# The second layer's bias in the last stage of a graph network: a float32r product of two rows in place of a bf16 product of three

## The chip, the cores and the metric

The kernel runs on one core of a Trainium2 chip. The metric is the device time of one execution in microseconds; before the change the median of three runs is 3501.94 us (3500.21 to 3508.02).

## What is computed

Two graph layers over 50,000 nodes of 256 features and 25,000 edges, each followed by a residual sum and a layer norm. The first is a graph attention layer of eight heads, the second a graph convolution. Cut to the second layer, where the change is:

```
x1   = layernorm(x + gat(x, edges))                 # 50000 x 256
w    = sigmoid(silu(edge_attr @ W1 + b1) @ W2 + b2) # one weight per edge
norm = dinv[row] * ew * dinv[col]                   # self loops included
out  = segment_sum((x1 @ Wc)[row] * norm, col) + bc
y    = layernorm(x1 + out)
```

`bc` is a row of 256 float32 values that is added to every node's row.

## The kernel before, in words

The program runs in five stages, one behind the other. Each stage has its own block with one instruction stream per engine, written out by hand; a helper (`pipeline`, line 41, or `blocks`, line 979) runs a list of steps with lags over the units of a stage, so the order of the work on each engine is the order of the steps in that list. Engines wait for each other by semaphores only.

1. Edge scores, 49 blocks of 512 edges (lines 211 to 393): gathers of both end rows, their difference, transposes on TensorE, and small products. One of them, line 355, multiplies the edge attributes by `W1`: its weights have three rows (the three attributes) and 128 columns, all in float32, and it follows the transposes of line 350. A float32 product is issued in two passes, each with a weight load and a product of its own.
2. Softmax over the edges of a node, degrees, and the preparation of the weights (lines 480 to 691). Here GpSimd splits `bc` into parts (lines 544 to 548), and SyncE copies the parts into the rows of `bc_parts` (lines 499 to 502), one partition each. GpSimd then waits for ScalarE's copy of the means (line 550) and prepares `cwo`, `out_bias` and `w_lo`.
3. The products of the edge differences with the eight heads in float32r, in a split into high and low parts (lines 736 to 919).
4. The first layer's residual, its projection and both norms, 392 tiles of 128 nodes (lines 1023 to 1271). The products of lines 1104 to 1106 and 1126 to 1128 are float32r, 128 rows by 128 columns of weights, 258 or 256 columns streamed; the transposes of lines 1093 and 1115 are float32. A shorter stage behind it (lines 1295 to 1396) scales the edge rows of the second layer and sums them up.
5. The last stage (lines 1430 to 1569), again 392 tiles of 128 nodes. GpSimd gathers the summed edge rows (line 1458), DVE mixes them with the node's own row (line 1535), TensorE transposes the mix (line 1471, two transposes), ScalarE copies it out of PSUM (line 1502), TensorE multiplies it by `wc` (line 1479, two float32 products, so four passes) and adds the bias (line 1481), DVE adds the residual (line 1543), then come the norm's statistics and ScalarE's scaling (line 1516), and SyncE stores the rows.

On TensorE one tile of the last stage is, in this order: two transposes of a tile two ahead, four passes over `wc`, one product for the bias. The bias product accumulates in the same PSUM bank as the passes ahead of it: its weights are ones (`ones3`, three rows by 128 columns), and its streamed operand is `bc_parts`, three rows by 256 columns in bf16, whose sum is `bc`. So a product of three rows stands between products of 128 rows, 392 times. DVE waits for it by `e_o`.

Of the kernel before, what the change touches and what calls it, by code (L numbers as in the profile page):

```python
# [6 lines left out]
FP32 = mybir.dt.float32  # L7
FP32R = mybir.dt.float32r
BF16 = mybir.dt.bfloat16
# [70 lines left out]
def build(nc, x, edge_index_cols, edge_dst_cols, edge_next_cols, dst_runs, edge_attr_t,  # L80
# [13 lines left out]
    with ctx:  # L94
        def sb(name, shape, dt=FP32, stack=ctx):
            return stack.enter_context(nc.sbuf_tensor(name, shape, dt))
# [23 lines left out]
        wc = sb("wc", [P, A, D])  # L120
        bgat = sb("bgat", [P, D + 1])
        out_bias = sb("out_bias", [P, D])
        bc_parts = sb("bc_parts", [3, D], BF16)
        ones3 = sb("ones3", [3, P], BF16)
        v_diff = sb("v_diff", [P, A, 2 * H])
        v_dst = sb("v_dst", [P, A, 2 * H])
        w1_sb = sb("w1_sb", [3, P])
# [48 lines left out]
        with ExitStack() as ph:  # L176
# [34 lines left out]
            with nc.Block() as block:  # L211
                @block.gpsimd
                def _(pool):
                    nc.gpsimd.memset(ident[:, :], 0.0).then_inc(s_const, 1)
                    nc.gpsimd.memset(one[:, :], 1.0).then_inc(s_const, 1)
                    nc.gpsimd.memset(eps_col[:, :], EPS).then_inc(s_const, 1)
                    nc.gpsimd.memset(ones3[:, :], 1.0).then_inc(s_const, 1)
                    hold(pool, s_const, 4, pool_gate)
                    nc.gpsimd.affine_select(out=ident[:, :], in_=ident[:, :], compare_op=ALU.not_equal, fill=1.0,
                                            base=0, pattern=[[-1, P]], channel_multiplier=1).then_inc(s_const, 1)  # L220
                    hold(pool, s_idx, 16, pool_gate)

                    def gather(b, s, q):

                        hold(pool, a_diff, b + 1 - SL, pool_gate)
                        hold(pool, a_xps, b + 1 - SL, pool_gate)
                        hold(pool, a_idx, b + 1, pool_gate)
                        for t in range(TB):
                            for rows, c in ((xs, t), (xd, TB + t)):
                                nc.gpsimd.indirect_dma_start(  # L230
                                    out=rows[:, s, t, :], out_offset=None, in_=x[:, :],
                                    in_offset=bass.IndirectOffsetOnAxis(ap=idx[:, s, c:c + 1], axis=0),
                                    bounds_check=N - 1, oob_is_err=False).then_inc(a_rows[s], 16)
                    pipeline(pool, EB, SL, SL, [(0, gather)])
                    nc.gpsimd.iota(edge_ids[:, :], pattern=[[P, ET]], base=0, channel_multiplier=1)
# [197 lines left out]
        with s_ph as ph:  # L433
# [30 lines left out]
            nxt_c = sb("nxt_c", [P, ET], I32, stack=ph)  # L464
            more = sb("more", [P, ET], FP32, stack=ph)
            bc_one = sb("bc_one", [1, D], stack=ph)
            bc_rest = sb("bc_rest", [1, D], stack=ph)
            bc_16 = sb("bc_16", [1, 3, D], BF16, stack=ph)
            GRP = [(j, min(4, CT - j)) for j in range(0, CT, 4)]
            w_loads = [  # L470
                (bias_bc[:, :], bias_gat.rearrange("h d -> (h d)").partition_broadcast(P)),
# [8 lines left out]
            with nc.Block() as block:  # L480
                @block.sync
                def _(sp):
                    hold(sp, s_zeroed, 2, sp_gate)
                    sp.dma_start(s_self[0:SP_ROWS, :], scores[0:H, :].rearrange("h (k c) -> (h k) c", k=K)).then_inc(s_score_load, 16)
                    sp.dma_start(s_edge[0:SP_ROWS, :], scores[H:2 * H, :].rearrange("h (k c) -> (h k) c", k=K)).then_inc(s_score_load, 16)
                    sp.dma_start(wpre[:, :], edge_pre.rearrange("o (p c) -> (o p) c", p=P)).then_inc(s_pre_load, 16)
                    for to, of in w_loads:
                        sp.dma_start(to, of).then_inc(s_wts, 16)
                    hold(sp, s_noedge, 1, sp_gate)
                    sp.dma_start(last_of.rearrange("(p c) o -> p (c o)", p=80), none_yet[:, :]).then_inc(s_nostore, 16)  # L490
                    hold(sp, s_same_in, 1, sp_gate)
                    sp.dma_start(same_row, same_bf[:, :]).then_inc(s_same_out, 16)
                    hold(sp, s_sig, 1, sp_gate)
                    sp.dma_start(edge_w, wpre[:, :]).then_inc(s_wstore, 16)
                    hold(sp, s_wstore, 16, sp_gate)
                    hold(sp, s_exp, 2, sp_gate)
                    sp.dma_start(s_edge[SP_ROWS:RP, :], edge_w.rearrange("p c -> (p c)").rearrange("(k c) -> k c", k=K)
                                 ).then_inc(s_wload, 16)
                    hold(sp, s_bc, 1, sp_gate)
                    for i in range(3):  # L500
                        sp.dma_start(bc_parts[i:i + 1, :], bc_16[:, i, :]).then_inc(s_bc_put, 16)
                    hold(sp, s_bc_put, 48, sp_gate)
                    hold(sp, s_same_out, 16, sp_gate)
                    hold(sp, s_nostore, 16, sp_gate)

                @block.gpsimd
                def _(pool):
                    done = [0]

                    def link(ins):  # L510

                        done[0] += 1
                        ins.then_inc(s_pool, 1)
                        pool.wait_ge(s_pool, done[0])

                    nc.gpsimd.memset(s_self[:, :], 0.0).then_inc(s_zeroed, 1)
                    nc.gpsimd.memset(none_yet[:, :], BIG).then_inc(s_noedge, 1)
                    link(nc.gpsimd.memset(ones[:, :], 1.0))
                    link(nc.gpsimd.memset(mean_m[:, :], 1.0 / D))
                    pool.wait_ge(s_wts, 16 * len(w_loads))  # L520

                    for h in range(H):
                        wh = w_sb[:, :, h * D:(h + 1) * D]
                        bh = bias_bc[:, h * D:(h + 1) * D]
                        g = gate_bc[:, h:h + 1]
                        if h == 0:
                            link(nc.gpsimd.tensor_scalar(m1[:, :, 0:D], wh, g, None, ALU.mult))
                            link(nc.gpsimd.tensor_scalar(bgat[:, 0:D], bh, g, None, ALU.mult))
                        else:
                            link(nc.gpsimd.tensor_scalar(head_w[:, :, :], wh, g, None, ALU.mult))  # L530
                            link(nc.gpsimd.tensor_tensor(m1[:, :, 0:D], m1[:, :, 0:D], head_w[:, :, :], ALU.add))
                            link(nc.gpsimd.tensor_scalar(head_b[:, :], bh, g, None, ALU.mult))
                            link(nc.gpsimd.tensor_tensor(bgat[:, 0:D], bgat[:, 0:D], head_b[:, :], ALU.add))
                    for a in range(A):
                        link(nc.gpsimd.tensor_tensor(m1[:, a, a * P:(a + 1) * P], m1[:, a, a * P:(a + 1) * P],
                                                     ident[:, :], ALU.add))

                    pool.wait_ge(s_wot_sb, 1)
                    for a in range(A):
                        link(nc.gpsimd.tensor_scalar(wg[:, a, :], wot[:, a, :], gam[:, a:a + 1], None, ALU.mult))  # L540
                        link(nc.gpsimd.tensor_scalar(bet_bc[:, a, :], ones[:, :], bet[:, a:a + 1], None, ALU.mult))
                    pool.sem_inc(s_wg, 1)

                    link(nc.gpsimd.tensor_copy(bc_16[:, 0, :], bc_one[:, :]))
                    link(nc.gpsimd.tensor_tensor(bc_rest[:, :], bc_one[:, :], bc_16[:, 0, :], ALU.subtract))
                    link(nc.gpsimd.tensor_copy(bc_16[:, 1, :], bc_rest[:, :]))
                    link(nc.gpsimd.tensor_tensor(bc_rest[:, :], bc_rest[:, :], bc_16[:, 1, :], ALU.subtract))
                    nc.gpsimd.tensor_copy(bc_16[:, 2, :], bc_rest[:, :]).then_inc(s_bc, 1)

                    pool.wait_ge(s_mean_sb, 1)  # L550
                    for a in range(A):
                        link(nc.gpsimd.tensor_tensor(cwo[:, a, :], wg[:, a, :], means[:, 0, :], ALU.subtract))
                    link(nc.gpsimd.tensor_tensor(out_bias[:, :], bo_row[:, :], means[:, 1, :], ALU.add))
                    pool.wait_ge(s_hi, 1)
                    link(nc.gpsimd.tensor_tensor(w_lo[:, :, :], w_sb[:, :, :], w_hi[:, :, :].bitcast(FP32), ALU.subtract))
# [860 lines left out]
        with ExitStack() as ph:  # L1416
# [13 lines left out]
            with nc.Block() as block:  # L1430
# [35 lines left out]
                def _(pe):  # L1466
# [8 lines left out]
                    def project(g, r, q):  # L1475
# [2 lines left out]
                        for a in range(A):  # L1478
                            nc.tensor.matmul(bank[2 + r % 4][:, 0:D], rt[:, r % 4, a, :], wc[:, a, :], start=a == 0, stop=False)  # L1479

                        last = nc.tensor.matmul(bank[2 + r % 4][:, 0:D], ones3[:, :], bc_parts[:, :], start=False, stop=True)  # L1481
                        last.then_inc(e_o, 1)
                    pipeline(pe, NT, U, 2, [(0, transpose), (2, project)])

# [127 lines left out]
```

## Time and profile before

| | |
|---|---|
| three runs, median (lowest, highest) | 3501.94 us (3500.21, 3508.02) |
| the profiled execution, its own time | 3508.72 us |
| its span, first to last instruction | 3506.9 us |
| TensorE's granted clock, mean of the span | 0.93 |
| last stage, first gather to end | about 2927 to 3507 us |
| busy in the span: TensorE, DVE, ScalarE, GpSimd | 88%, 73%, 49%, 63% |

All durations of the prediction are from the one profiled execution. In its rows PE is TensorE's products and PEld its weight loads; a load lies beside the product ahead of it where it can. DVE is VectorE, ACT ScalarE, POOL GpSimd, SP SyncE. Starts and durations in the timeline are microseconds with two decimals; `x4` behind a row means that four instructions were merged into it, and `[0.33 <-issue]` that the engine sat idle for 0.33 us before it and that nothing the trace shows released it. A shape such as `3*128 3x256` is three rows by 128 columns of weights and three rows by 256 columns streamed. The trace writes f32 for float32r operands of TensorE too. A product's end is modelled by the profiler: it includes the way through the array, so that products that follow each other overlap in the timeline.

### The profile page before, as it was taken

The numbers are of one execution on the slowest core, as the hardware profiler recorded it, in microseconds if no ns is written. First come the engines' busy times: TensorE is split into PE (matmuls) and PEld (weight loads), VectorE is DVE, ScalarE is ACT, GpSimd is POOL, SyncE is SP. The second block draws the span as 40 slices with busy tenths as digits, with TensorE's granted clock in tenths as the row PEclk, the third lists the DMA queues.
The fourth block names the chain that finished last, engine by engine and source line by source line (L and its number), as shares of the span: only waits on it lengthen the run. The fifth ranks groups of instructions, "written<-read, shape, count | busy, mean of one in ns | idle before, by whom it ended". The sixth has DMA issues, their size and how long they took to land. (4 is left out here: it accounts for less than half of the span.)

```text
span 3506.9 us, 68639 instructions
## 1 busy us (share of the span) xinstructions
PE 3075.1 (88%) x16716; PEld 2391.3 (68%) x16716; DVE 2575.8 (73%) x6371; ACT 1726.4 (49%) x3945; POOL 2209.8 (63%) x2174
## 2 busy tenths in 40 slices
PE   4888783499999999999987999999994557999998
PEld 1333331388888888888877999999994554666665
DVE  4332335768777777777777999999994556888887
ACT  1222222122222222222226999999994555777777
POOL 7777775634334433433437888888876776777774
PEclk8988886699999999999998999999996768999999
DMA  5444442011111111111114555555546886776776
GB/s 158 157 156 154 151 157 77 27 35 43 54 53 52 44 54 53 46 51 53 54 41 123 166 162 159 163 167 162 159 137 187 230 231 175 221 217 215 221 218 194
DMA packets 266414, 453.89 MB, mean 129 GB/s; under 512 B 57704, under 2 KB 182602, under 8 KB 265974
## 3 DMA queue, kind: packets, MB, share of 16 engines
q1 hardware_dynamic: 193934, 334.36, 29.2%
q0 software_dynamic: 72128, 118.90, 13.5%
q8 instruction: 20, 0.33, 0.0%
q14 instruction: 36, 0.29, 0.0%
q10 hardware_dynamic: 296, 0.00, 0.0%
HBM read 332.66 MB, written 183.59 MB: 147 GB/s over the span
## 5 line engine op out<-in xcount | busy, mean ns | idle before, releaser
L834 DVE SCALAR_TENSOR_TENSOR acc<-bank,beta_cols_sb,acc 128x256 f32<-128x256 f32 x1176 | 506.1, 477 | 265.9 <-PE bank L897 262.5
L895 PE MATMUL bank<-w_hi,hi 128*128 128x512 f32 x1568 | 614.9, 392 | 15.6 <-POOL lo L766 15.6
L896 PE MATMUL bank<-w_lo,hi 128*128 128x512 f32 x1568 | 610.9, 390 | 0.0
L897 PE MATMUL bank<-w_hi,lo 128*128 128x512 f32 x1568 | 610.8, 390 | 0.0
L1458 POOL DMA_INDIRECT gin_e<-gcn_tab,lidx_e x392 | 402.4, 1027 | 157.1 <-issue 136.1
L766 POOL TENSOR_TENSOR lo<-dt,hi 128x1024 fp32r<-128x1024 f32 x49 | 117.2, 2393 | 593.6 <-ACT hi L800 580.5
L807 ACT ACTIVATE acc<-bank,beta_cols_sb 128x256 f32<-128x256 f32 x392 | 164.8, 474 | 655.6 <-PE bank L897 641.6
L1063 POOL DMA_INDIRECT gin<-gat_tab,lidx x392 | 396.6, 1012 | 108.3 <-issue 101.4
L1479 PE MATMUL bank<-wc,rt_e 128*128 128x256 f32 x1568 | 404.3, 380 | 0.0
L895 PEld LDWEIGHTS bank<-w_hi,hi 128*128 128x128 f32 x1568 | 294.8, 188 | 75.4 <-issue 15.8
L897 PEld LDWEIGHTS bank<-w_hi,lo 128*128 128x128 f32 x1568 | 294.8, 188 | 61.4
L896 PEld LDWEIGHTS bank<-w_lo,hi 128*128 128x128 f32 x1568 | 295.0, 188 | 59.6
L316 DVE TENSOR_TENSOR df<-xs,xd 128x1024 f32<-128x1024 f32 x49 | 60.0, 1224 | 324.6 <-DMA xd<-in_x,idx 324.6
L1479 PEld LDWEIGHTS bank<-wc,rt_e 128*128 128x128 f32 x1568 | 267.9, 191 | 20.5
L1104 PE MATMUL bank<-m_hi,xt_hi 128*128 128x258 f32 x784 | 259.0, 330 | 3.0 <-DVE res L1219 3.0
L1126 PE MATMUL bank<-cwo_hi,rt_hi 128*128 128x256 f32 x784 | 253.5, 323 | 1.0 <-DVE y L1241 1.0
L776 POOL DMA_INDIRECT last_of<-note x196 | 194.1, 990 | 88.3 <-issue 46.7
L1186 ACT ACTIVATE xo<-y,shift,rstd 128x256 f32<-128x256 f32 x392 | 231.2, 593 | 31.4 <-DVE shift L1265 31.3
L230 POOL DMA_INDIRECT xd<-in_x,idx x196 | 207.4, 1058 | 59.7 <-issue 59.4
L230 POOL DMA_INDIRECT xs<-in_x,idx x196 | 201.5, 1028 | 68.5 <-issue 58.2
L1302 POOL DMA_INDIRECT xr<-x_tab,idx_d x196 | 195.8, 999 | 72.5 <-issue 56.1
L1071 POOL TENSOR_TENSOR xb<-xin,out_bias 128x1024 f32<-128x1024 f32 x98 | 235.8, 2406 | 2.1
(228 smaller groups left out, 8022.8 us busy)
## 6 DMA issues: line engine op xcount, KB each, us to landing
x_tab<-xo SPq DMA_DIRECT2D x98, 520.0 KB, 4.6
xin<-in_x SPq DMA_DIRECT2D x98, 512.0 KB
x1in<-x_tab SPq DMA_DIRECT2D x98, 512.0 KB
out_x<-xo_e SPq DMA_DIRECT2D x98, 512.0 KB, 2.8
gat_tab<-grow SPq DMA_DIRECT2D x49, 520.0 KB, 3.7
gcn_tab<-trow SPq DMA_DIRECT2D x49, 520.0 KB
diff_t<-d_t SPq DMA_DIRECT2D x49, 512.0 KB, 3.2
dt<-diff_t SPq DMA_DIRECT2D x49, 512.0 KB, 4.1
```

The lines of the kernel that those rows point to most:

```text
L230: nc.gpsimd.indirect_dma_start(out=rows[:, s, t, :], out_offset=None, in_=x[:, :], in_offset=bass.IndirectOffsetOnAxis(ap=idx[:, s, c:c + ...
L834: nc.vector.scalar_tensor_tensor(acc[:, t % 2, h, :], bank[n][:, h * D:(h + 1) * D], beta_cols_sb[:, 2 * n + h, bass.ds(u, 1)], acc[:, t % ...
L895: nc.tensor.matmul(bank[n][:, :], hi[:, s, a, e], w_hi[:, a, w], start=a == 0, stop=False)
L896: nc.tensor.matmul(bank[n][:, :], hi[:, s, a, e], w_lo[:, a, w], start=False, stop=False)
L897: last = nc.tensor.matmul(bank[n][:, :], lo[:, s, a, e], w_hi[:, a, w], start=False, stop=a == A - 1)
L1063: nc.gpsimd.indirect_dma_start(out=gin[:, s, t, :], out_offset=None, in_=gat_tab[:, :], in_offset=bass.IndirectOffsetOnAxis(ap=lidx[:, s, ...
L1071: nc.gpsimd.tensor_tensor(xb[:, s, :, :], xin[:, s, :, :], out_bias[:, :].unsqueeze(1).to_broadcast([P, TB, D]), ALU.add).then_inc(c_xb, 1)
L1104: nc.tensor.matmul(to, xt_hi[:, r % XT, a, :], m1_hi[:, a, :], start=a == 0, stop=False)
L1126: nc.tensor.matmul(to, rt_hi[:, r % RT, a, :], cwo_hi[:, a, :], start=a == 0, stop=False)
L1186: nc.scalar.activation(xo[:, s, t, 0:D], y[:, s, t, :], ACT.Identity, bias=shift[:, s, t:t + 1], scale=rstd2[:, s, t:t + 1]).then_inc(c_fi ...
L1458: nc.gpsimd.indirect_dma_start(out=gin[:, s, t, :], out_offset=None, in_=gcn_tab[:, :], in_offset=bass.IndirectOffsetOnAxis(ap=lidx[:, s, ...
L1479: nc.tensor.matmul(bank[2 + r % 4][:, 0:D], rt[:, r % 4, a, :], wc[:, a, :], start=a == 0, stop=False)
```

## The change

`bc` is split in two parts in place of three. The first is `bc` rounded to float32r, the second the difference, rounded in its turn. `bc_parts` and the ones become two rows of float32r; the ones are written as float32 and copied to float32r by GpSimd. SyncE makes two transfers in place of three. The bias product of the last stage multiplies two rows of float32r in place of three of bf16. On TensorE the instructions keep their number and order; GpSimd has two fewer, SyncE one transfer fewer.

```diff
-        bc_parts = sb("bc_parts", [3, D], BF16)
-        ones3 = sb("ones3", [3, P], BF16)
+        bc_parts = sb("bc_parts", [2, D], FP32R)
+        ones2_f = sb("ones2_f", [2, P])
+        ones2 = sb("ones2", [2, P], FP32R)
...
-                    nc.gpsimd.memset(ones3[:, :], 1.0).then_inc(s_const, 1)
+                    nc.gpsimd.memset(ones2_f[:, :], 1.0).then_inc(s_const, 1)
...
-            bc_rest = sb("bc_rest", [1, D], stack=ph)
-            bc_16 = sb("bc_16", [1, 3, D], BF16, stack=ph)
+            bc_pair = sb("bc_pair", [1, 2, D], FP32R, stack=ph)
...
-                    for i in range(3):
-                        sp.dma_start(bc_parts[i:i + 1, :], bc_16[:, i, :]).then_inc(s_bc_put, 16)
-                    hold(sp, s_bc_put, 48, sp_gate)
+                    for i in range(2):
+                        sp.dma_start(bc_parts[i:i + 1, :].bitcast(FP32), bc_pair[:, i, :].bitcast(FP32)).then_inc(s_bc_put, 16)
+                    hold(sp, s_bc_put, 32, sp_gate)
...
-                    link(nc.gpsimd.tensor_copy(bc_16[:, 0, :], bc_one[:, :]))
-                    link(nc.gpsimd.tensor_tensor(bc_rest[:, :], bc_one[:, :], bc_16[:, 0, :], ALU.subtract))
-                    link(nc.gpsimd.tensor_copy(bc_16[:, 1, :], bc_rest[:, :]))
-                    link(nc.gpsimd.tensor_tensor(bc_rest[:, :], bc_rest[:, :], bc_16[:, 1, :], ALU.subtract))
-                    nc.gpsimd.tensor_copy(bc_16[:, 2, :], bc_rest[:, :]).then_inc(s_bc, 1)
+                    link(nc.gpsimd.tensor_copy(ones2[:, :], ones2_f[:, :]))
+                    link(nc.gpsimd.tensor_copy(bc_pair[:, 0, :], bc_one[:, :]))
+                    nc.gpsimd.tensor_tensor(bc_pair[:, 1, :], bc_one[:, :], bc_pair[:, 0, :].bitcast(FP32), ALU.subtract
+                                            ).then_inc(s_bc, 1)
...
-                        last = nc.tensor.matmul(bank[2 + r % 4][:, 0:D], ones3[:, :], bc_parts[:, :], start=False, stop=True)
+                        last = nc.tensor.matmul(bank[2 + r % 4][:, 0:D], ones2[:, :], bc_parts[:, :], start=False, stop=True)
```

## Rows read from the trace of the kernel before

**Rows 1.** The page's chain that ended last: shares of the span, by engine and line.

```profile
PE 16%; issue 0%; ACT 0%; POOL 0%; DMA 0%; DVE 0%; ACTq 0%; POOLq 0%
PE bank L1479 10%; PE bank L1471 4%; PE bank L1481 2%; POOL gin_e L1458 0%; DMA gin_e<-gcn_tab,lidx_e 0%; ACT xo_e L1516 0%; ACT gin_e L1488 0%; POOL fill_e L1450 0%; DVE st_e L1547 0%; DVE mix L1535 0%; ACTq L1430 0%; DVE y_e L1543 0%; POOLq L1458 0%; ACT rstd_e L1509 0%; DVE mv_e L1553 0%
```

**Rows 2.** Busy time of each engine in two stretches of the last stage.

```profile
core 0: us, PE busy (x) PEld busy (x) DVE busy (x) ACT busy (x) POOL busy (x), PEclk, DMA share, GB/s
...
2960.00:3200.00 240.00, 240.00 (x1165) 156.32 (x1163) 212.74 (x791) 187.66 (x417) 174.06 (x170) 1.00 0.72 219
3200.00:3494.00 294.00, 294.00 (x1427) 191.75 (x1427) 260.06 (x962) 229.73 (x510) 198.77 (x194) 1.00 0.70 213
```

**Rows 3.** Line 1481, the bias product: ns min/median/max, idle before it, who waited.

```profile
L1481 PEld LDWEIGHTS bank<-bc_parts,ones x392: 90/90/91, 2932.1 to 3497.2; 3*128 3x128 bf16 x196
L1481 PE MATMUL bank<-bc_parts,ones x392: 277/278/278, 2932.1 to 3497.2; 3*128 3x256 bf16 x196
...
  issue: 130.1, 392
...
  DVE y_e L1543: 35.0, 152
```

**Rows 4.** Timeline of one tile on TensorE, last stage: start us, us, engine line.

```profile
3100.30 0.28 PE L1481 MATMUL bank<-bc_parts,ones 3*128 3x256 bf16 x1
...
3100.78 1.03 PE L1479 MATMUL bank<-wc,rt_e 128*128 128x256 f32 x4
...
3101.43 0.38 PE L1479 MATMUL bank<-wc,rt_e 128*128 128x256 f32 x1
3101.74 0.28 PE L1481 MATMUL bank<-bc_parts,ones 3*128 3x256 bf16 x1
...
3101.74 0.09 PEld L1481 LDWEIGHTS bank<-bc_parts,ones 3*128 3x128 bf16 x1 [0.33 <-issue]
3101.95 0.14 PEld L1471 LDWEIGHTS bank<-ident,mix 128*128 128x128 f32 x1
```

**Rows 5.** Timeline of float32r products of 128 rows in the fourth stage.

```profile
2301.30 0.39 PE L1104 MATMUL bank<-m_hi,xt_hi 128*128 128x258 f32 x1
2301.53 0.28 PE L1105 MATMUL bank<-m_lo,xt_hi 128*128 128x258 f32 x1
...
2301.30 0.19 PEld L1104 LDWEIGHTS bank<-m_hi,xt_hi 128*128 128x128 f32 x1
...
2302.47 0.28 PE L1127 MATMUL bank<-cwo_lo,rt_hi 128*128 128x256 f32 x1
2302.59 0.28 PE L1128 MATMUL bank<-cwo_hi,rt_lo 128*128 128x256 f32 x1
...
2302.48 0.19 PEld L1128 LDWEIGHTS bank<-cwo_hi,rt_lo 128*128 128x128 f32 x1
```

**Rows 6.** Timeline of the three-row float32 product in the first stage.

```profile
301.64 0.49 PE L350 MATMUL bank<-ident,xd 128*128 128x128 f32 x3
302.06 1.12 PE L355 MATMUL bank<-attr,w_sb 3*128 3x512 f32 x2
...
302.06 0.29 PEld L355 LDWEIGHTS bank<-attr,w_sb 3*128 3x128 f32 x2 [0.17 <-issue]
```

**Rows 7.** Line 355, that product, both passes: ns min/median/max, idle before it.

```profile
L355 PEld LDWEIGHTS bank<-attr,w_sb x98: 181/184/333, 30.9 to 544.5; 3*128 3x128 f32 x98
L355 PE MATMUL bank<-attr,w_sb x98: 587/692/1217, 30.9 to 545.4; 3*128 3x512 f32 x98
...
  issue: 10.6, 49
```

**Rows 8.** Timeline of the preparation on GpSimd: the split's last copy, and what follows.

```profile
649.83 0.39 POOL L548 CAST bc<-bc_rest 1x256 bf16<-1x256 f32 x1
...
651.92 3.38 POOL L552 TENSOR_TENSOR cwo<-wg,means 128x256 f32<-128x256 f32 x2 [1.70 <-ACT means L577]
```

**Rows 9.** GpSimd's gathers of the last stage: busy us, mean ns, idle before, releasers.

```profile
L1458 POOL DMA_INDIRECT gin_e<-gcn_tab,lidx_e x392 | 402.4, 1027 | 157.1 <-issue 136.1 <-ACT gin_e L1488 21.0
```

**Rows 10.** Line 1479, the passes over wc: ns min/median/max.

```profile
L1479 PE MATMUL bank<-wc,rt_e x1568: 379/379/634, 2930.4 to 3496.9; 128*128 128x256 f32 x196
```

## Prediction

> **What bounds the kernel now.** I read the chain of waits first, because the change sits in one stage and only the end of the program can pay for it. Of the whole span 16% is TensorE in the last stage: 10% the product with `wc`, 4% the transposes, 2% the bias product that is changed [rows 1]. Nothing else has a share worth naming, so that stage is a string of TensorE work from 2930 us to the end. Busy time by stretch says the same: TensorE is busy for 240.00 of 240 us and 294.00 of 294 us, at a granted clock of 1.00 (the 2.4 GHz level), while DVE stands at 212.74 and 260.06 [rows 2]. So whatever the change adds to TensorE for one row tile is paid 392 times, and what it saves there is kept until another engine fills up.
>
> Next the changed line by itself. 392 weight loads of 90 ns and 392 products of 278 ns, and ahead of each load the loader sat idle with nothing released that the trace could name: 130.1 us, 0.33 us each time [rows 3]. The timeline shows where [rows 4]. One tile is 1.44 us (bias product at 3100.30, the next at 3101.74). The last pass over `wc` starts at 3101.43 and lasts to 3101.81; the bias load starts at 3101.74. The bias product ends at 3102.02; the load of the next transpose starts at 3101.95. Both loads begin 0.07 us before the product ahead of them ends, and neither lies beneath it. Among products of 128 rows it is otherwise: a load starts 0.01 us after the product ahead has started (2302.48 after 2302.47) and is hidden whole [rows 5]. So the bias costs two edges at which TensorE runs empty, besides its own stream.
>
> **Which property makes those edges: the type or the three rows?** The change alters the type and hardly the rows (three to two), so this decides. The first stage has the case that separates them: a product of three rows in float32, right behind float32 transposes of 128 rows [rows 6]. There the type stays and only the rows change, and the picture is that of the bias: the last transpose ends at 302.13, the load starts at 302.06, 0.07 us before, and the loader waited for nothing named, in all 49 blocks [rows 7]. So the edges belong to the change from 128 rows to a few, and two rows of float32r will have them too.
>
> **The change part by part.**
>
> *The edges.* They stay, by that reading: 0.
>
> *The weight load inside them.* It isn't hidden, so its length counts. Today it is three rows of bf16, 90 ns; three rows of float32 take 184 ns [rows 3, 7]. What this does to the product behind it can be read in two places. In the first stage the two passes of the three-row product differ in this alone: the first, behind the exposed load, lasts 692 ns, the second, whose load is hidden, 587 ns, so 105 ns [rows 7]. In the fourth stage a float32r product whose load starts with it lasts 0.39 us and the one behind it 0.28 us, so 0.11 us [rows 5]. A load of 128 float32 or float32r columns costs 105 to 110 ns where nothing covers it.
>
> *The product itself.* 256 columns of float32r behind a hidden load last 0.28 us [rows 5], and the bf16 bias product behind its exposed load lasts 278 ns [rows 3]. So the bf16 load costs next to nothing on top, and the new product lasts 278 + 105 = 383 ns. Since the next load starts 0.07 us before the end of the product, each tile grows by 105 ns: 392 x 0.105 = **41.2 us**. Bounds: from below 0, if a load of two rows were as cheap as the bf16 one is now; from above 0.11 x 392 = 43 us. I take 105 ns since it is from the case nearest to the new one, three rows of float32 on the same two edges.
>
> The Trainium skill has a rule on this that speaks against the change ("TensorE: Matmul & The Clock Gate", section on weight-path perf modes): 128 weights of a type other than FP32 get the fast weight load, measured there at about twice the speed, FP32 weights don't. An estimate from that page's 1.2 columns per ns for a normal load, halved for the fast one, would be 107 - 53 = 54 ns a tile, or 21 us in all; the rows here show 105 ns, and the sum keeps to the rows. The same skill ("TensorEngine Tiling (Array Packing)", Key Properties) says that a change of the array's tiling mode drains TensorE, which agrees with the 0.07 us of [rows 4, 6].
>
> *Preparation.* GpSimd issues three instructions (two copies, one subtraction) where it issued five (three copies, two subtractions), and SyncE two small transfers where it issued three. The five ended at 650.22 us, and then GpSimd idled 1.70 us for ScalarE's copy of the means [rows 8]. A GpSimd that is done a microsecond or so earlier waits that much longer: 0. If that cover were missing, it would be some 1 us of gain, nothing here. The transfers are read 2300 us later. The memset of the ones is one small instruction before and after.
>
> *Other engines in the last stage.* They gain slack. DVE waited 35.0 us in all for the bias product already [rows 3], and will wait longer.
>
> **Sum.** 0 + 41.2 + 0. The profiled execution took 3508.7 us, so its like would take 3549.9 us. It stands 6.8 us above the median of the three timed runs (3501.94), with no stage that I could blame; I forecast for the median: 3501.9 + 41.2 = **3543 us**, slower by 1.2%. A measurement can tell some 0.2% (7 us) from no change.
>
> **The rivals.**
>
> *1. The float32r load is taken ahead, and the edges vanish: faster.* The mechanism is that the bf16 type, not the row count, keeps the load from starting beneath the product ahead. Place: the loads at 3101.74 and 3101.95. It decides if they start within 0.01 us of the product ahead in place of 0.31 us and 0.21 us behind. From 3101.43 to 3101.95 is 0.52 us now; a pass over `wc` is (1.03 - 0.38) / 3 = 0.22 us [rows 4] and a float32r product 0.12 us from the one before [rows 5], so 0.34 us would do, 0.18 us less, 70 us in the stage. Not all of it would be kept: GpSimd's gathers take 402.4 us and need 136.1 us between them that nothing releases [rows 9], 538.5 / 392 = 1.37 us a tile against 1.44 now. So the gain ends at 0.07 x 392 = 27 us: 3475 us. For it: the loads of float32r between float32 products of 128 rows are hidden in the fourth stage. Against: 49 of 49 three-row loads of [rows 7], where no type changes. The Trainium skill's page on TensorE ("Step-by-step", on LDWEIGHTS) says that loads are pulled ahead of running products where they go to the background buffer, and that the row count doesn't matter for a load's time; taken alone that is this rival.
>
> *2. The load of two rows is as cheap as the bf16 load.* Then nothing moves: 3502 us. Against: three rows of float32 take 184 ns where 128 rows of float32r take 0.19 us [rows 5, 7], so rows don't shorten a load.
>
> *3. The clock gives way.* TensorE is empty for more of each tile, and in the second half of the stage or all along it drops to the lower level. A pass over `wc` lasts up to 634 ns instead of 379 there [rows 10], and by the spacing of passes a tile would grow by about its own 1.5 us. A tenth of the stage at that level, 39 tiles, would cost some 58 us on top: 3600 us. Against: the clock is at 1.00 through both stretches [rows 2] with the same two edges in every tile, and the change adds a load, not a wait for another engine.
>
> *4. Two rows of float32r run as float32 does, in two passes at half the rate.* The three-row float32 product of 512 columns takes two such passes. Here that would be a second pass, and 0.22 us each instead of 0.11: about 0.33 us more, 130 us on top, some 3670 us. Against: the float32r products of the fourth stage run as one pass each, 0.12 us apart [rows 5].
>
> **How the numbers follow.** Forecast 84%, rival 1 7%, rival 2 4%, rival 3 3%, rival 4 2%. Slower: 84 + 3 + 2 = 89%; same 4%; faster 7%. The range of the forecast: from 82 ns a tile (32 us: 3534 us), below the 105 read, to 3557 us, which holds the sum made on the profiled execution (3549.9 us) and a load of some 120 ns. It holds nearly all of the forecast's 84%, and leaves out the rivals, 16%.
>
> **What would show it.** In the changed profile the load of the bias takes some 185 ns instead of 90, the product some 383 instead of 278; the load still starts 0.31 us after the start of the last pass over `wc`; the next transpose's load starts 0.31 us after it instead of 0.21; a tile takes 1.55 us; TensorE stays at 100% and the clock at 1.00; DVE waits longer for the bias product. Wrong, if the idle time ahead of the bias load falls below 0.1 us a tile (rival 1), if the product keeps its 278 ns (rival 2), if the clock in the stage falls below 1.00 (rival 3), or if there are 784 bias products (rival 4).

## The result

The changed kernel takes 3536.23 us (median of five executions, 3535.86 to 3542.39), the kernel before 3500.21 us in the same comparison (3497.49 to 3508.02): a ratio of 1.0103, 95% interval 1.0090 to 1.0116. It is slower by 36.0 us; forecast were 41.2. The profiled execution of the changed kernel took 3542.39 us, its span is 3540.6 us.

The chain that ended last, on the page of the changed kernel. Line numbers are one lower behind the split of the bias, so 1478, 1470 and 1480 answer to 1479, 1471 and 1481 of [rows 1].

```profile
PE 17%; ACT 0%; DVE 0%; issue 0%; DMA 0%; POOL 0%; ACTq 0%; POOLq 0%
PE bank L1478 10%; PE bank L1470 4%; PE bank L1480 3%; ACT xo_e L1515 0%; DMA gin_e<-gcn_tab,lidx_e 0%; DVE mix L1534 0%; DVE lidx_e L1525 0%; ACT gin_e L1487 0%; POOL gin_e L1457 0%; DVE st_e L1546 0%; ACTq L1429 0%; DVE y_e L1542 0%; ACT rstd_e L1508 0%; POOLq L1457 0%; DVE mv_e L1552 0%
```

TensorE alone bounds the last stage still; the share of the bias line rose from 2% to 3%. Busy time by stretch, in the columns of [rows 2]:

```profile
2960.00:3200.00 240.00, 240.00 (x1090) 160.79 (x1090) 201.45 (x736) 175.38 (x389) 157.72 (x157) 1.00 0.64 205
3200.00:3494.00 294.00, 294.00 (x1334) 196.76 (x1333) 248.43 (x908) 215.31 (x477) 190.47 (x191) 1.00 0.64 204
```

TensorE is full as before and its clock stays at 1.00, but it got through 1090 products in 240 us instead of 1165. (The edges count as busy here: the duration of a bias product begins with its exposed load, as the timeline below shows.) All other engines are busy for less of the time. The bias line, against [rows 3]:

```profile
L1480 PEld LDWEIGHTS bank<-bc_parts,ones x392: 180/181/283, 2926.3 to 3530.7; 2*128 2x128 f32 x196
L1480 PE MATMUL bank<-bc_parts,ones x392: 378/379/578, 2926.3 to 3530.7; 2*128 2x256 f32 x196
...
  issue: 130.5, 392
...
  DVE y_e L1542: 63.6, 191
```

The load takes 181 ns instead of 90, the product 379 instead of 278, and the idle time ahead of the load is the same 0.33 us as before. DVE waits 63.6 us for the product instead of 35.0. The timeline of one tile, against [rows 4]:

```profile
3101.49 0.59 PE L1478 MATMUL bank<-wc,rt_e 128*128 128x256 f32 x2
3102.02 0.38 PE L1480 MATMUL bank<-bc_parts,ones 2*128 2x256 f32 x1
...
3102.01 0.18 PEld L1480 LDWEIGHTS bank<-bc_parts,ones 2*128 2x128 f32 x1 [0.33 <-issue]
3102.32 0.20 PEld L1470 LDWEIGHTS bank<-ident,mix 128*128 128x128 f32 x2
```

The passes over `wc` end at 3102.08 and the bias load starts 0.07 us before that; the bias product ends at 3102.40 and the transpose's load starts 0.08 us before. Both edges are there as they were, and from the bias load to the next one it is 0.31 us instead of 0.21. In the last stage that is the whole difference: 0.10 us for each of 392 tiles. From the first bias product to the last the stage takes 3530.7 - 2926.3 = 604.4 us, against 3497.2 - 2932.1 = 565.1 us before: 39.3 us more. That lies within the interval of the comparison, whose bounds are 31.5 and 40.6 us.

In the preparation GpSimd waits for the means, as forecast:

```profile
648.24 0.28 POOL L544 CAST ones<-ones_f 2x128 fp32r<-2x128 f32 x1 [0.18 <-POOL bet_bc L541]
648.58 0.39 POOL L545 CAST bc_pair<-bc_one 1x256 fp32r<-1x256 f32 x1
649.05 0.71 POOL L546 TENSOR_TENSOR bc_pair<-bc_one,bc_pair 1x256 fp32r<-1x256 f32 x1
652.72 3.39 POOL L551 TENSOR_TENSOR cwo<-wg,means 128x256 f32<-128x256 f32 x2 [2.95 <-ACT means L576]
```

The split takes 1.52 us from its first start to its last end (648.24 to 649.76) instead of 2.77 (647.45 to 650.22), and the idle time behind it grew by the same 1.25 us, from 1.70 us [rows 8] to 2.95 us. Nothing of it reaches the end.

One kernel of the experiments below, that with the bias product issued twice, took 4130 and 4137 us in two of its five executions, in the profiled one of them with a granted clock of 0.50 (the 1.2 GHz level) from 2930 us to the end, which is what rival 3 names; its comparison rests on the other three.

### The profile page after: what moved, and what is told of

It is laid out like the page before. It is cut to its first block and busy times, and to the rows that moved or that the text cites. A ratio compares the mean times of both kernels' runs of the same rounds, so it can differ in the third digit from the quotient of the medians.

```text
span 3540.6 us, 68636 instructions
## 1 busy us (share of the span) xinstructions
PE 3110.9 (88%) x16716; PEld 2424.9 (68%) x16716; DVE 2517.3 (71%) x6371; ACT 1712.1 (48%) x3945; POOL 2199.3 (62%) x2172
## 5 line engine op out<-in xcount | busy, mean ns | idle before, releaser
L1457 POOL DMA_INDIRECT gin_e<-gcn_tab,lidx_e x392 | 394.9, 1007 | 202.7 <-ACT gin_e L1487 102.2
L1501 ACT ACTIVATE rt_e<-bank 128x256 f32<-128x256 f32 x392 | 149.3, 381 | 175.2 <-PE bank L1470 175.1
```

Of the source, the lines that this page charges most:

```text
L1457: nc.gpsimd.indirect_dma_start(out=gin[:, s, t, :], out_offset=None, in_=gcn_tab[:, :], in_offset=bass.IndirectOffsetOnAxis(ap=lidx[:, s, ...
```

## The experiments

Two things are tested: what makes the two edges at which TensorE runs empty (the count of rows, or the type), and what makes the 0.10 us a tile (the exposed load of float32r, or anything else of the change).

### The bf16 product with 128 rows

```diff
-        bc_parts = sb("bc_parts", [3, D], BF16)
-        ones3 = sb("ones3", [3, P], BF16)
+        bc_parts = sb("bc_parts", [P, D], BF16)
+        ones3 = sb("ones3", [P, P], BF16)
...
+                    nc.gpsimd.memset(bc_parts[:, :], 0.0).then_inc(s_const, 1)
```

> The kernel before, with the bf16 bias product widened from 3 to 128 rows; rows 3 to 127 of bc_parts are zero, so the sum is the same. Theory (a product of few rows between products of 128 makes the two edges, whatever its type): the bias load starts within 0.02 us of the start of the last pass over wc instead of 0.31 us, the next transpose's load too, the PE work of a tile falls from 1.44 to about 1.21 us, and the gathers of GpSimd (1.27 to 1.37 us a tile) set the pace: 27 to 66 us faster than before, 3435 to 3475 us. Rival (the bf16 type between float32 products makes the edges): no change, 3500 us, loads still 0.31 us behind.

Measured: 3461.23 us, ratio 0.9878 (0.9862 to 0.9895) to the kernel before. Line 1482 of this kernel, the bias product, with no line of idle time behind it any more, and the timeline of a tile:

```profile
L1482 PEld LDWEIGHTS bank<-bc_parts,ones x392: 97/98/152, 2925.4 to 3449.0; 128*128 128x128 bf16 x196
L1482 PE MATMUL bank<-bc_parts,ones x392: 272/273/421, 2925.8 to 3449.3; 128*128 128x256 bf16 x196
```

```profile
3100.77 1.03 PE L1480 MATMUL bank<-wc,rt_e 128*128 128x256 f32 x4
3101.64 0.27 PE L1482 MATMUL bank<-bc_parts,ones 128*128 128x256 bf16 x1
3101.74 0.38 PE L1472 MATMUL bank<-ident,mix 128*128 128x128 f32 x2
...
3101.42 0.10 PEld L1482 LDWEIGHTS bank<-bc_parts,ones 128*128 128x128 bf16 x1
3101.64 0.25 PEld L1472 LDWEIGHTS bank<-ident,mix 128*128 128x128 f32 x2
```

The last of the four passes over `wc` starts at 3101.42 (3100.77 + 1.03 - 0.38). The bias load starts with it, 0.22 us before its own product, and the load of the transpose starts with the bias product. The type is bf16 between float32 as in the kernel before; only the rows differ. So the type doesn't make the edges. It also shows what the bf16 load adds to its product where it is exposed: 278 - 273 = 5 ns.

### The float32r product with 128 rows

The same two sizes raised in the changed kernel, `bc_parts` and the ones to 128 rows of float32r, the rest of `bc_parts` zero.

> The changed kernel, with the float32r bias product widened from 2 to 128 rows, the others zero. Theory (row count makes the edges): the edges go here too, the 181 ns load is hidden, tile as in the bf16 case, 3435 to 3475 us, and bf16 and float32r differ by under 0.2%. Rival (the type alone): float32r of 128 rows is fast and bf16 of 128 rows is not. Rival (float32r loads are dear anyway): stays near 3536 us.

Measured: 3461.85 us, ratio 0.9887 (0.9871 to 0.9904). The two types are 0.02% apart. That alone would not show them equal on TensorE, as another engine sets the pace here (see the kernel without a bias product); the timeline below does. The load is as long as ever:

```profile
L1481 PEld LDWEIGHTS bank<-bc_parts,ones x392: 190/190/337, 2924.4 to 3447.4; 128*128 128x128 f32 x196
L1481 PE MATMUL bank<-bc_parts,ones x392: 465/467/775, 2924.5 to 3447.4; 128*128 128x256 f32 x196
```

The product's 467 ns are not 467 ns of TensorE, as the timeline shows:

```profile
3100.94 1.03 PE L1479 MATMUL bank<-wc,rt_e 128*128 128x256 f32 x4
3101.61 0.47 PE L1481 MATMUL bank<-bc_parts,ones 128*128 128x256 f32 x1
3101.92 0.38 PE L1471 MATMUL bank<-ident,mix 128*128 128x128 f32 x2
...
3101.59 0.19 PEld L1481 LDWEIGHTS bank<-bc_parts,ones 128*128 128x128 f32 x1
```

The last of the four passes starts 1.03 - 0.38 = 0.65 us after the first, at 3101.59; the bias load starts with it and the bias product 0.02 us behind it. The product ends at 3102.08, 0.49 us after that pass has started, as the bf16 product does (3101.91 after 3101.42). So what it is longer by is a wait for the pass ahead, counted into its duration. From the start of the last pass to the transposes it is 0.33 us here and 0.32 with bf16, against 0.52 before: the hidden load costs nothing that these rows show.

### Two rows of bf16

The bias product of the kernel before reads rows 0 and 1 alone (`ones3[0:2, :]`, `bc_parts[0:2, :]`), so that the third part of the bias is left out.

> The kernel before with the third part of the bias left out: two rows of bf16. Theory (the added 100 ns a tile are the exposed float32r load, not the number of rows): nothing moves, load 90 ns, product 278 ns, 3500 us within 0.2%. Rival (two rows are dearer than three): towards 3536 us.

Measured: 3504.58 us, ratio 1.0002 (0.9993 to 1.0012), and the line reads as with three rows:

```profile
L1481 PEld LDWEIGHTS bank<-bc_parts,ones x392: 90/90/99, 2928.2 to 3493.8; 2*128 2x128 bf16 x196
L1481 PE MATMUL bank<-bc_parts,ones x392: 277/278/390, 2928.2 to 3493.8; 2*128 2x256 bf16 x196
```

Three rows to two is worth nothing either way; with the same two rows, the type alone is worth 101 ns a tile.

### No bias product

The product of line 1481 is taken out and the second pass over `wc` closes the sum, so the second layer's bias is left out.

> The kernel before without the bias product of the last stage, so the second layer's bias is left out. Theory: the product's own 0.12 us and both edges go, PE needs 1.09 us a tile and another engine sets the pace (GpSimd's gathers at 1.27 to 1.37 us a tile): no more than 10 us faster than the 128-row products. Rival (PE still bounds without the edges): faster than the 128-row products by 0.12 x 392 = 47 us.

Measured: 3459.88 us, ratio 0.9878 (0.9862 to 0.9895), as with the 128-row products: once the edges are gone, nothing is left to gain on the bias, because TensorE no longer sets the pace. The chain that ended last, which was 16% TensorE before [rows 1]:

```profile
issue 6%; POOL 5%; DMA 2%; PE 1%; ACT 1%; DVE 0%; POOLq 0%; DVEq 0%; ACTq 0%
```

Who waited for whom between 2960 and 3440 us (total, times, longest):

```profile
PEld bank L1471 <- DVE mix L1533: 125.4, 325, 2.2
POOL gin_e L1458 <- issue: 104.2, 342, 0.3
...
DVE mix L1533 <- DMA gin_e<-gcn_tab,lidx_e: 44.4, 56, 2.2
```

TensorE now waits for the mix, the mix for the gathered rows, and GpSimd, which issues the gathers, for hardly anything that the trace names. Its row in the kernel with 128 rows of bf16, against [rows 9]:

```profile
L1459 POOL DMA_INDIRECT gin_e<-gcn_tab,lidx_e x392 | 404.8, 1033 | 121.0 <-issue 112.7 <-ACT gin_e L1489 7.7 <-DVE lidx_e L1527 0.6
```

(404.8 + 121.0) / 392 = 1.34 us a tile, and the stage takes 523.6 us from the first bias load to the last, for 391 steps. Busy and idle time of an engine add up to the stage whatever bounds it; what speaks for the gathers is that only 8.3 of the 121.0 us have another engine as releaser, and that the chain runs through them (issue 6% and POOL 5% of the span in that kernel too).

### Where the edges begin: 64 and 65 rows

The changed kernel with `bc_parts` and the ones of 64 rows, and of 65, the rest zero.

> The changed kernel with the float32r bias product widened to 64 rows, 2 to 63 zero. Theory (any count of rows that takes a smaller part of the array than 128 makes the edges): as the changed kernel, 3536 us, loads 0.31 us behind the last pass over wc, product 379 ns. Rival (only a few rows do): as with 128 rows, 3462 us.

> The same with 65 rows. Theory: 65 rows need the whole array as 128 do, the edges go, 3462 us. Rival (only the full 128 rows are free of edges, as every row less has its own setting): 3536 us.

Measured: 3540.83 us with 64 rows, ratio 1.0109 (1.0092 to 1.0126); 3459.14 us with 65, ratio 0.9871 (0.9854 to 0.9887). One row of zeros more is worth 82 us. The line of 64 rows:

```profile
L1481 PEld LDWEIGHTS bank<-bc_parts,ones x392: 182/183/183, 2922.9 to 3527.3; 64*128 64x128 f32 x196
L1481 PE MATMUL bank<-bc_parts,ones x392: 380/381/382, 2922.9 to 3527.3; 64*128 64x256 f32 x196
...
  issue: 130.2, 392
```

and of 65 rows, with no idle time listed behind it:

```profile
L1481 PEld LDWEIGHTS bank<-bc_parts,ones x392: 190/190/337, 2930.6 to 3452.0; 65*128 65x128 f32 x196
```

64 rows behave as two, 65 as 128. This was run with float32r alone; bf16 was run with 2, 3 and 128 rows.

### The product issued twice

The changed kernel with the two-row product twice in a row into the same sum, so that the bias is added twice.

> The changed kernel with the float32r bias product of two rows issued twice in a row, so the bias is added twice. Theory (edges and the exposed load are paid for each change between 128 rows and few, not for each product of few rows): the second load lies beneath the first product, a tile grows by the second product's 0.11 to 0.12 us, 43 to 47 us in all: 3579 to 3583 us. Rival (each product of few rows pays its own exposed load and edge): 0.3 us a tile more, 120 us in all: 3656 us.

Measured: 3585.9 us, ratio 1.0235 (1.0214 to 1.0255) to the kernel before, 3 us above the theory's 3579 to 3583 us and far from the rival's 3656. The same kernel once more:

> The changed kernel with the bias product issued twice, once more, for a profile with the last stage at a granted clock of 1.00. Theory: the first load starts 0.31 us after the last pass over wc and the first product lasts about 379 ns; the second load starts within 0.12 us of the first, the second product lasts about 280 ns and starts some 0.22 us after the first (the 0.11 us of the exposed load and its own stream); a tile takes about 1.65 us, 3585 us in all. Rival (each product of few rows has its own edge): the second product starts 0.31 us after the first and lasts 379 ns too.

Measured: 3590.1 us, ratio 1.0248 (1.0218 to 1.0278). Both products, each by its line:

```profile
L1480 PEld LDWEIGHTS bank<-bc_parts,ones x392: 181/181/181, 2929.0 to 3579.4; 2*128 2x128 f32 x196
L1480 PE MATMUL bank<-bc_parts,ones x392: 380/380/383, 2929.0 to 3579.4; 2*128 2x256 f32 x196
...
  issue: 130.3, 392
...
L1481 PEld LDWEIGHTS bank<-bc_parts,ones x392: 184/184/184, 2929.1 to 3579.5; 2*128 2x128 f32 x196
L1481 PE MATMUL bank<-bc_parts,ones x392: 275/276/277, 2929.2 to 3579.6; 2*128 2x256 f32 x196
```

The second load is as long as the first, but the loader wasn't idle ahead of it, and its product lasts 276 ns instead of 380. So the exposed load of two rows of float32r costs 104 ns, and it is paid at the change between 128 rows and few, not by each product of few rows.

### The scatter of the fourth stage

In the profiles the fourth stage lasts 763 us in the kernel before and 755 us in the changed one, 8 us that the change shouldn't give. Both kernels were profiled once more.

> The kernel before, once more with a profile. Theory (the fourth stage's 763 us in the profile of before against 755 us in that of the changed kernel is the scatter of one execution, not the change): its fourth stage, first to last product of line 1104 or 1126, takes about 755 us here, the last stage 566 us, the time about 3500 us. Rival (the change in the layout of SBUF or in the preparation made the fourth stage 8 us faster): 763 us again.

> The changed kernel once more with a profile. Theory: the last stage takes 606 us again (567 with the kernel before), whatever the fourth stage takes, which is 755 or 763 us by the execution; the time is 3535 to 3543 us.

Measured: 3499.19 us for the kernel before, a single execution, and 3545.29 us for the changed one, 2 us above what was expected; its ratio of 1.0120 (1.0091 to 1.0150) is to the kernel before in its own comparison, 3504.54 us. First to last product of line 1104 and of line 1479 in the kernel before, this time:

```profile
L1104 PE MATMUL bank<-m_hi,xt_hi x784: 281/358/565, 1859.9 to 2615.0; 128*128 128x258 f32 x196
...
L1479 PE MATMUL bank<-wc,rt_e x1568: 379/379/635, 2920.8 to 3487.3; 128*128 128x256 f32 x196
```

and of the same products in the changed kernel:

```profile
L1103 PE MATMUL bank<-m_hi,xt_hi x784: 281/324/563, 1863.4 to 2618.9; 128*128 128x258 f32 x196
...
L1478 PE MATMUL bank<-wc,rt_e x1568: 379/379/635, 2926.0 to 3532.4; 128*128 128x256 f32 x196
```

The fourth stage takes 755.1 and 755.5 us, the last 566.5 and 606.4. So the 763 us go with the execution and not with the kernel before (they came again with the 65 rows, 1863.1 to 2625.8 us), and the last stage's difference is 39.9 us here and 39.4 us by the same line in the first two profiles. What sets the fourth stage to the one or the other is open. In the 752 us from 1863 on DVE was busy for 746.7 and 746.6 us in the two executions with 763 us, and for 692.5 to 695.7 us in the kernel before and the changed one with 755 us.

## Why the prediction came out as it did

*The edges stay*: shown. Widening either type to 128 rows removes them, two rows of either type keep them, and with float32r the step lies between 64 and 65. The three-row float32 product of the first stage [rows 6, 7] was the right witness. The Trainium skill's rule that a change of the array's tiling mode drains TensorE ("TensorEngine Tiling (Array Packing)", Key Properties) fits these runs. That the row count is what sets such a mode is an inference: the runs show the step and the late loads, not the mode. The Trainium skill's sentence that the row count doesn't matter for a load's time ("TensorE: Matmul & The Clock Gate", Step-by-step) agrees with the load's length here (181 ns with 2 rows, 190 with 128); whether a load is pulled ahead did depend on the rows.

*The exposed load, 105 ns a tile*: measured 101. The exposed load itself costs 104 ns; the forecast set the bf16 load at nothing, where it is 5 ns, and took the product behind it as 278 ns, where float32r has 276 and bf16 273. 104 + 276 - 278 gives 102, and 392 x 0.101 = 39.6 us is the whole stage, of which the rows show 39.3 us over 391 steps. The estimate from the Trainium skill's fast weight load ("TensorE: Matmul & The Clock Gate", Weight-path perf modes), 21 us, had the sign and half of the size. In length the rows agree with it, 90 ns against 181; in cost on this edge the bf16 load is not half of a float32r load but a twentieth, 5 ns against 104.

*The preparation, nothing*: shown, its 1.25 us went into GpSimd's wait for the means.

*The forecast's own base*: the sum made on the profiled execution came to 3549.9 us, and the profiled execution of the changed kernel took 3542.4 us; 8 us of that base were the fourth stage's 763 us in the execution that had been profiled. The median forecast, 3543 us, lies 7 us above the 3536.2 us of the comparison: 1.6 us of it are the mis-sized load, 1.7 us the base (3501.9 against 3500.2 us in the comparison), and the other 3.6 us, by which the medians differ less than the last stage does, are within the scatter of single executions (3535.9 to 3546.2 us over seven of the changed kernel).

*The rivals*: rival 2 fell with the 181 ns load, rival 3 with the clock of 1.00 from 2960 to 3494 us in both profiles of the changed kernel, rival 4 with the 392 products. Rival 1 has its place: its result is what 65 or more rows give. Its price was mis-sized, though, at 27 us where the 128-row kernels gained about 41. The step that failed was the cap: it took all of GpSimd's 136.1 us of idle time with no releaser as necessary. With TensorE out of the way that falls to 112.7 us, and the 21 us for ScalarE's refills, which the rival's 1.37 us a tile left out, to 7.7. Between 3100 and 3112 us the idle time ahead of a gather is 0.30 or 0.31 us in the kernel with 128 rows of bf16; in the kernel before it is so too, but for two gathers, four apart, with 0.60 and 0.59 us. What made those longer is not shown.

## What to carry to other kernels

When a product of few rows stands between products of 128, look whether its load starts beneath the product ahead; where it starts only 0.07 us before that product's end, as here, the way into the small product and the way out of it cost an edge each, and a type whose load is long makes the first edge longer. Padding the operands with zero rows to more than 64 took both edges away and made this kernel 1.1 to 1.3% faster than the one before the change (3459 to 3462 us), and bf16 and float32r of 128 rows came out equal. And an idle time that nothing releases, on an engine that doesn't bound, isn't all necessary: it gave way by a sixth when the stage got faster.

## What was not expected of the hardware

The prediction spoke of 128 rows and a few, and not of where few ends: with float32r the step lies between 64 and 65 rows, 3540.83 against 3459.14 us, as the expectation of those two runs had it. The prediction took the exposed bf16 load for next to nothing from the length of one product; measured it is 5 ns, while its row in the trace says 90. So a load's duration was not its price here, and neither were the 467 ns of a product that starts early and waits.
